# Closing stage of the mean layer rebuilt on a PSUM buffer per chunk, and two ScalarE steps of the embedding stage swapped

**Profile.** One profiled execution on the slowest core, in us unless ns is written; L12 is line 12 of the kernel. 1 busy time (PEld: TensorE's weight loads), 2 busy tenths in 40 slices (PEclk: granted clock), 3 DMA queues, 4 the chain that ended last, 5 costly groups with the idle time before them and its releaser, 6 DMA issues. The chain is left out here.

```text
span 5896.4 us, 92206 instructions
## 1 busy us (share of the span) xinstructions
PE 4214.6 (71%) x24069; PEld 3471.9 (59%) x24069; DVE 3755.6 (64%) x8396; ACT 1533.3 (26%) x2511; POOL 3623.3 (61%) x3663
## 2 busy tenths in 40 slices
PE   5999999999968888888856655555553333333793
PEld 3888888887658888888845555555532223222231
DVE  4999999998558888888884444444453333333573
ACT  3766667665221111111132000000010000000571
POOL 1677777775047777777504777777437777777003
PEclk8999999999979888888877677777775555555796
DMA  5433333333334444444353333333331111111243
GB/s 167 123 104 103 104 103 103 106 102 90 103 100 109 110 104 105 101 103 106 75 154 101 103 101 102 102 102 102 114 82 25 25 25 25 25 25 25 69 113 104
DMA packets 417573, 537.47 MB, mean 91 GB/s; under 512 B 200349, under 2 KB 289577, under 8 KB 417353
## 3 DMA queue, kind: packets, MB, share of 16 engines
q0 software_dynamic: 154912, 381.74, 23.8%
q1 hardware_dynamic: 262442, 152.99, 9.8%
HBM read 482.43 MB, written 58.81 MB: 92 GB/s over the span
## 5 line engine op out<-in xcount | busy, mean ns | idle before, releaser
L495 POOL DMA_INDIRECT l_rows<-tmp_tab,l_idx x2496 | 2524.6, 1011 | 869.9 <-issue 727.2
L1989 PE MATMUL l_psa<-l_sel,l_rows 128*128 128x128 f32 (+1 forms) x4992 | 1026.3, 384 | 1130.5 <-DMA l_rows<-tmp_tab,l_idx 1043.5
L1989 PEld LDWEIGHTS l_psa<-l_sel,l_rows 128*128 128x128 f32 (+1 forms) x4992 | 897.8, 253 | 1259.4 <-issue 857.6
L1899 DVE TENSOR_TENSOR acc<-acc,l_psa 128x256 f32 (+1 forms) x1664 | 583.9, 351 | 1304.5 <-PE l_psa L1989 1123.8
L1159 POOL DMA_INDIRECT l_rows<-tmp_tab,l_idx x832 | 890.9, 1071 | 301.7 <-issue 219.4
L793 PE MATMUL l_psw<-l_fw,l_ssp 128*128 128x256 f32 x3328 | 763.0, 383 | 0.0
L793 PEld LDWEIGHTS l_psw<-l_fw,l_ssp 128*128 128x128 f32 x3328 | 616.7, 190 | 153.0 <-issue 77.2
L1473 PE MATMUL l_psa<-l_sel,l_rows 128*128 128x128 f32 x3328 | 598.3, 308 | 34.7 <-DVE acc L1361 26.6
L1361 DVE TENSOR_TENSOR acc<-acc,l_psa 128x384 f32 x832 | 460.8, 554 | 169.3 <-issue 67.9
L1473 PEld LDWEIGHTS l_psa<-l_sel,l_rows 128*128 128x128 f32 x3328 | 501.3, 216 | 60.8 <-DVE acc L1361 36.2
L512 DVE TENSOR_TENSOR l_sel<-iota,rel 128x512 f32<-128x512 f32 x624 | 426.2, 684 | 26.4 <-issue 13.9
(11 more groups left out here) (308 smaller groups left out, 5579.6 us busy)
## 6 DMA issues: line engine op xcount, KB each, us to landing
l_rows<-tmp_tab,l_idx POOLq DMA_INDIRECT x3328
l_edge<-in_edge_t SPq DMA_DIRECT2D x104, 256.0 KB
tmp_x<-n_X SPq DMA_DIRECT2D x39, 512.0 KB
n_X<-in_x SPq DMA_DIRECT2D x26, 512.0 KB
tmp_tab<-n_O POOLq DMA_DIRECT2D x26, 512.0 KB
l_win<-tmp_att_tab SPq DMA_DIRECT2D x832, 8.0 KB
n_X<-tmp_x SPq DMA_DIRECT2D x26, 512.0 KB
l_lo_b<-tmp_lo_row SPq DMA_DIRECT2D x52, 256.0 KB
```

What stands on the lines that cost most here:

```text
L495: nc.gpsimd.indirect_dma_start(out=rows[r][:, t, :], out_offset=None, in_=table[:, :], in_offset=bass.IndirectOffsetOnAxis(ap=idx[q][:, j: ...
L1899: nc.vector.tensor_tensor(a, a, p, ALU.add).then_inc(added, 1)
L1989: last = nc.tensor.matmul(by_tile(b)[0:n, t, k * P:(k + 1) * P], rows[b][:, t, f:f + n], sel[b][:, t, :], start=True, stop=True)
```

**Old kernel.**

| | us |
|---|---|
| median of three runs | 5895.27 |
| lowest, highest | 5891.54, 5900.13 |
| profiled execution, first to last instruction | 5896.4 |
| PE busy | 4214.6 |
| DVE busy | 3755.6 |
| POOL busy | 3623.3 |
| ACT busy | 1533.3 |
| embedding stage, first chunk loaded to last table store issued | about 9 to 114 |
| closing stage of the mean layer, first DMA to the next phase's first instruction | 4227 to 4360 |

**Task.**

```python
h = jnp.maximum(_layernorm(x, axis=-1), 0.0)
x = x + _L0_gnn_ref(h, edge_index, edge_weight, edge_attr_64, ...)   # continuous filters
h = jnp.maximum(_layernorm(x, axis=-1), 0.0)
x = x + _L1_gnn_ref(h, edge_index, ...)                              # attention
h = jnp.maximum(_layernorm(x, axis=-1), 0.0)
x = x + _L2_gnn_ref(h, edge_index, L2_gnn_W, L2_gnn_b)               # mean over neighbours
h = jnp.maximum(_layernorm(x, axis=-1), 0.0)
x = x + _L3_gnn_ref(h, edge_index, L3_gnn_W1, ...)                   # two GCN convolutions
# mean layer: agg = segment_sum(h[col], row);  out = agg * inv_deg[:, None]
# GCN layer:  xw = x @ W1; out = segment_sum(dinv[s] * dinv[d] * xw[s], d), self loops included
```

**Change tried.** In the embedding stage ACT's step now does `relu` of chunk s-1 ahead of `copy_out` of chunk s-2. Nothing else changes there.

The closing stage of the mean layer is written anew:

- Each chunk has one PSUM buffer of 1024 columns out of four (`psU`), which holds in turn the sums turned back, the chunk turned over, the product (columns 0 to 255) and the table turned over (columns 512 to 1023). The pairs `psT` and `psO` and the copy to `stage` go; PE transposes straight from `acc`.
- The normalization moves from DVE to ACT (`Identity` with a scale and a bias), with the shift computed by a small DVE instruction.
- The two matmuls of 512 columns and DVE's multiply by `dinv_r` go. Instead PE turns the finished, scaled table chunk `O` over (`flip`, four transposes), and ACT copies it to `acc3` (`own_columns`).
- PE's step is turn of s-2, back of s, flip of s-3, product of s-2. ACT's is relu of s-2, normalize s-1, own columns of s-3, logarithm and exponential of s. DVE's is shift of s-1, residual and statistics of s, table of s-2. There are 16 steps in place of 15.
- The ring of `x` buffers has four places in place of three; SP issues the store of chunk n ahead of the load of chunk n+3.

```diff
@@ -453,10 +453,10 @@
                 def step(at):
                     if at(0):
                         nm.deviations(act, at(0))
+                    if at(1):
+                        nm.relu(act, at(1), mm_done)
                     if at(2):
                         copy_out(nc, act, ph, O, psO, at(2), mm_done, stored, o_done)
-                    if at(1):
-                        nm.relu(act, at(1), mm_done)
                 staggered(act, step, 2)
...
-def nodes_mean(nc, dram, sh, acc, dinv_r, acc3, inv, dinv_c):
-    AHEAD = 3
+def nodes_mean(nc, dram, sh, acc, acc3, inv, dinv_c):
+    DEEP = 4
     with Phase(nc, "n3") as ph:
-        nm = Norm(ph, sh, AHEAD)
         w = ph.sb("w", [P, KH, H3])
-        stage = pair_of(ph, "stage", [P, KH, CN])
+        X = [ph.sb(f"X{r}", [P, CT, D]) for r in range(DEEP)]
+        norm, hT = pair_of(ph, "norm", [P, CT, D]), pair_of(ph, "hT", [P, KH, CN])
         O = pair_of(ph, "O", [P, CT, H3])
-        psO = psum_pair(ph, "psO")
+        stats, mv = pair_of(ph, "stats", [P, CT, 6]), pair_of(ph, "mv", [P, CT, 2])
+        std, rstd, shift = (pair_of(ph, n, [P, CT]) for n in ("std", "rstd", "shift"))
+        ps = ph.ps("psU", DEEP * CT * D)
+        psU = [ps[:, r * CT * D:(r + 1) * CT * D] for r in range(DEEP)]
...
+        def unrolled(step):
+            for s in range(CHUNKS + 3):
+                step(*(s - j if 0 <= s - j < CHUNKS else None for j in range(4)))
+        def after(eng, sem, n):
+            if n > 0:
+                eng.wait_ge(sem, n)
...
-                    if n + AHEAD - 1 < CHUNKS:
-                        load(n + AHEAD - 1)
                     sp.wait_ge(x_done, n + 1)
+                    sp.dma_start(node_rows(dram["x3"], n), X[n % DEEP][:, :, :]).then_inc(x_stored[n % DEEP], 16)
+                    if n + DEEP - 1 < CHUNKS:
+                        load(n + DEEP - 1)
...
-                def step(at):
-                    if at(0):
-                        c = at(0)
-                        if not (isinstance(c.n, int) and c.n < 2):
-                            act.wait_ge(back_done, c.n - 1)
-                        for k in range(KH):
-                            last = nc.scalar.activation(stage[c.p][:, k, :], acc[:, k, bass.ds(c.n * CN, CN)], ACT.Copy)
-                        last.then_inc(staged, 1)
-                    if at(1):
-                        nm.relu(act, at(1), mm_done)
-                    if at(0):
-                        nm.deviations(act, at(0))
-                staggered(act, step, 1)
+                def relu(n):
+                    act.wait_ge(xT_done, n + 1)
+                    after(act, mm_done, n - 1)
+                    flat = hT[n % 2][:, :, :].rearrange("p k n -> p (k n)")
+                    for lo, hi in BANKS:
+                        last = nc.scalar.activation(flat[:, lo:hi], psU[n % DEEP][:, lo:hi], ACT.Relu)
+                    last.then_inc(hT_done, 1)
+                def own_columns(n):
+                    act.wait_ge(flipped, n + 1)
+                    nc.scalar.activation(acc3[:, n * CN:(n + 1) * CN], psU[n % DEEP][0:H3, CN:2 * CN], ACT.Copy).then_inc(copied, 1)
+                def normalize(n):
+                    act.wait_ge(shift_done, n + 1)
+                    after(act, xT_done, n - 1)
+                    for t in range(CT):
+                        last = nc.scalar.activation(norm[n % 2][:, t, :], X[n % DEEP][:, t, :], ACT.Identity,
+                                                    bias=shift[n % 2][:, t:t + 1], scale=rstd[n % 2][:, t:t + 1])
+                    last.then_inc(norm_done, 1)
+                def deviations(n):
+                    act.wait_ge(mv_done, n + 1)
+                    nc.scalar.activation(std[n % 2][:, :], mv[n % 2][:, :, 1], ACT.Ln,
+                                         bias=sh["eps"][:, 0:1]).then_inc(log_done, 1)
+                    act.wait_ge(log_done, n + 1)
+                    after(act, shift_done, n - 1)
+                    after(act, norm_done, n - 1)
+                    nc.scalar.activation(rstd[n % 2][:, :], std[n % 2][:, :], ACT.Exp, scale=-0.5).then_inc(std_done, 1)
+                def step(new, mid, old, last):
+                    if old is not None:
+                        relu(old)
+                    if mid is not None:
+                        normalize(mid)
+                    if last is not None:
+                        own_columns(last)
+                    if new is not None:
+                        deviations(new)
+                unrolled(step)
...
+                def shifts(n):
+                    dve.wait_ge(std_done, n + 1)
+                    after(dve, norm_done, n - 1)
+                    nc.vector.scalar_tensor_tensor(out=shift[n % 2][:, :], in0=mv[n % 2][:, :, 0], scalar=-1.0,
+                                                   in1=rstd[n % 2][:, :], op0=ALU.mult, op1=ALU.mult).then_inc(shift_done, 1)
...
-                def scaled(c):
-                    dve.wait_ge(mm_done, c.n + 3)
-                    wait_stored(dve, ph, o_stored, c)
-                    col = bass.ds(c.n * CN, CN)
-                    nc.vector.tensor_tensor(acc3[:, col], psO[c.p][0:H3, 512:512 + CN], dinv_r[:, col], ALU.mult)
-                    nc.vector.tensor_tensor(O[c.p][:, :, :], psO[c.p][:, 0:CT * H3].rearrange("p (t n) -> p t n", n=H3),
-                                            dinv_c[:, bass.ds(c.n * CT, CT)].unsqueeze(2).to_broadcast([P, CT, H3]),
...
+                def table(n):
+                    dve.wait_ge(mm_done, n + 1)
+                    after(dve, o_stored[n % 2], 16 * (n // 2))
+                    after(dve, flipped, n - 1)
+                    nc.vector.tensor_tensor(O[n % 2][:, :, :], psU[n % DEEP][:, 0:CT * H3].rearrange("p (t n) -> p t n", n=H3),
+                                            dinv_c[:, n * CT:(n + 1) * CT].unsqueeze(2).to_broadcast([P, CT, H3]),
                                             ALU.mult).then_inc(o_done, 1)
-                def step(at):
-                    if at(2):
-                        scaled(at(2))
-                    if at(0):
-                        residual(at(0))
-                        nm.normalize(dve, at(0))
-                staggered(dve, step, 2)
+                def step(new, mid, old, last):
+                    if mid is not None:
+                        shifts(mid)
+                    if new is not None:
+                        residual(new)
+                    if old is not None:
+                        table(old)
+                unrolled(step)
-                def unstage(c):
-                    pe.wait_ge(staged, c.n + 1)
-                    pe.wait_ge(o_done, c.n + 1)
+                def back(n):
+                    after(pe, copied, n - DEEP + 1)
                     for t in range(CT):
                         for k in range(KH):
                             col = t * D + k * P
-                            last = nc.tensor.transpose(psO[c.p][:, col:col + P], stage[c.p][:, k, t * P:(t + 1) * P],
+                            last = nc.tensor.transpose(psU[n % DEEP][:, col:col + P], acc[:, k, n * CN + t * P:n * CN + (t + 1) * P],
                                                        sh["ident"][:, :])
                     last.then_inc(back_done, 1)
-                def tables(c):
-                    pe.wait_ge(nm.hT_done, c.n + 3)
...
+                def turn(n):
+                    pe.wait_ge(norm_done, n + 1)
+                    for k in range(KH):
+                        for t in range(CT):
+                            j = k * CT + t
+                            last = nc.tensor.transpose(psU[n % DEEP][:, j * P:(j + 1) * P],
+                                                       norm[n % 2][:, t, k * P:(k + 1) * P], sh["ident"][:, :])
+                    last.then_inc(xT_done, 1)
+                def product(n):
+                    pe.wait_ge(hT_done, n + 1)
                     for t in range(CT):
                         for k in range(KH):
-                            nc.tensor.matmul(psO[c.p][:, t * H3:(t + 1) * H3], nm.hT[c.p][:, k, t * P:(t + 1) * P],
-                                             w[:, k, :], start=(k == 0), stop=(k == KH - 1))
-                    for k in range(KH):
-                        last = nc.tensor.matmul(psO[c.p][0:H3, 512:512 + CN], w[:, k, :], nm.hT[c.p][:, k, :],
-                                                start=(k == 0), stop=(k == KH - 1))
+                            last = nc.tensor.matmul(psU[n % DEEP][:, t * H3:(t + 1) * H3], hT[n % 2][:, k, t * P:(t + 1) * P],
+                                                    w[:, k, :], start=(k == 0), stop=(k == KH - 1))
                     last.then_inc(mm_done, 1)
-                def step(at):
-                    if at(0):
-                        unstage(at(0))
-                    if at(1):
-                        nm.transpose(pe, at(1))
-                        tables(at(1))
-                staggered(pe, step, 1)
```

(29 more changed lines are left out.)

43 lines of the change are left out of this document (23 added, 20 removed).

**Effect.** New time over old: 0.987, so faster.

The kernel after takes 5818.82 us (median of 4 runs, 5818.09 to 5824.33); the kernel before, on the same chip, 5893.41 (5888.99 to 5900.13). The ratio is 0.987, 95% interval 0.9858 to 0.9882: 74.6 us faster by the medians, where 69 were predicted. 5818.82 us lies inside the prediction's own range, 5815 to 5842. The profiled executions have spans of 5816.7 and 5896.4, so 79.7 less.

| stretch of the profiled execution | before | after | difference | predicted |
|---|---|---|---|---|
| start to end of the embedding stage | 122.8 | 102.7 | -20.1 | -18 |
| the five phases between, not touched | 4104.5 | 4100.3 | -4.2 | 0 |
| closing stage of the mean layer | 132.8 | 78.8 | -54.0 | -51 |
| the rest, not touched | 1536.3 | 1534.9 | -1.4 | 0 |

What follows compares the result with a forecast made beforehand. No engine was full; closed loops of waits between engines bounded the embedding stage and the mean layer's closing stage. Gains of 18 + 51 = 69 us off 5896.4 gave 5827.4, predicted as 5827; own range 5815 to 5842, 8-in-10 range 5812 to 5855.

Steps and rivals of the forecast that it cites:

- 18 taken and 19.0 worked out: Embedding stage: the swap's gain, 19.0 us from the last product's end, 18 us taken, bounds 12 to 20.
- the 1.4 us worked out: Embedding stage: copy, pair and normalize take 3.0 of 4.45 us, leaving 1.4 us to spare, so PE does not wait.
- Rival D: Embedding stage: the swap does nothing because the normalization becomes what the product waits for; 5845 us, chance .05.
- Long and short steps: Mean stage: a ReLU late behind the pair makes one step of 4.4 and one of 4.9 us; period 4.65.
- the 4.37 that was taken as DVE's least: Mean stage: DVE's load per chunk, 4.37 us, the period's lower bound if no engine waits for a queue.
- The 1.8 for a cold last product: Mean stage: 1.8 us added for the last product at 1.2 GHz, part of 4.3 us counted for the clock.
- The last chain: Mean stage: the way from the last residual to the end of the last table, 11.2 us with .2 for hand-offs.
- the long loop: Mean stage: turn of s-2 to turn of s, 8.4 us over two steps, or 4.2 a step.
- The bounds of 38 to 56: Mean stage: limits on the gain of 51 us, from periods between 4.37 and 5.5 us.
- Both are long done: Mean stage: back's wait for own columns of s-4 and the table's for the flip of s-2 were called already satisfied.
- Rival C: Mean stage: the table, flip, own columns, back round closes in one step of 13.2 us; 5925 us, chance .03.
- Rival A: Mean stage: PE stays at 1.2 GHz throughout, gaining a microsecond there; 5877 us, or 5852 if half the time; chance .10.

Runs made afterwards that it cites:

- e1: Kernel before with only the embedding stage's swap (ReLU ahead of the copy); 5878.47 us, ratio 0.9968.
- e5: Kernel before, embedding copy still ahead of the ReLU but of the chunk three steps old instead of two; 5882.95 us, ratio 0.9971.
- e9: Kernel before without the mean stage's two 512-column matmuls, DVE's multiply kept, own-edge sums left out; 5900.65 us, ratio 1.0002.
- e2: Kernel after with the embedding stage's old order, so the mean stage's rewrite alone; 5842.02 us, ratio 0.9897.
- e10: Kernel after with PE turning back the new chunk ahead of turning over the normalized one in the mean stage; 5839.5 us, ratio 0.9901.
- e8: Kernel after with three PSUM buffers instead of four in the mean stage and the flip ahead of the turning back; 5880.2 us, ratio 0.9967.
- e11: Kernel before with the 512-column matmuls kept on PE but nobody waiting for them, own columns not the reference's; 5883.65 us (single run).
- e3: Kernel after with own columns from two 512-column matmuls and DVE's multiply instead of flip and ACT's copy; 5843.75 us, ratio 0.9903.
- e6: Kernel after with the mean stage's product replaced by sixteen transposes of the same operand per chunk; 5821.65 us (single run).
- e4: Kernel after with the mean stage's normalization back on DVE in place of the shift; 5833.92 us, ratio 0.9884.

**Why the prediction was right, and where its sizes were off.**

**Embedding: mechanism right, 20.1 us for 18 taken and 19.0 worked out.** e1 and e5 both show that the ReLU was late because ACT's queue held a copy that waited for the running product. The period is 4.33, not 4.45: the transposes follow the product's start by 3.45, not 3.55. The normalization has less to spare than the 1.4 us worked out: it ends at 57.04 (55.44 + 1.60) and the transposes that need it start at 57.92 (53.59 + 4.33), .88 later. It took 1.60 for 1.38, and its chain began .31 behind the transposes, with the copy; PE still doesn't wait. The last product ends at 91.84, where 92.95 was worked out, though the third started at 45.81 for 45.63. Rival D falls with e1's 18.9 us. How well 18 was sized one pair of traces can't tell: the same code ends this stage at 119.8 to 122.8 us in the four kernels with the old order and at 102.4 to 104.1 in the eight with the swap or the lag, by the means 18.1 apart. And 1.7 us of the 20.1 are the clock in the last product, 5.41 us at a granted clock of .68 in before but 3.72 at 1.00 in e9, which has the same embedding code.

**Mean stage: mechanism right, 54.0 us for 51.** Long and short steps came as foretold, 4.85 and 4.2 for 4.9 and 4.4, because the ReLU stands behind the pair. From the first residual to the last table it is 68.7 for 71.3, and the terms went like this. Twelve steps at 4.53 are 1.4 us less than at 4.65; the short steps even lie under the 4.37 that was taken as DVE's least. The clock was 1.2 GHz until 4217 and again for 3 us from 4224.6, which made one residual wait 2.1 us: two steps of 5.89 and 6.34 for 4.85, together 2.5 us, just what was counted for it. The 1.8 for a cold last product did not come, it ran at full clock. The last chain took 11.8 for 11.2, because the normalization stands behind a ReLU on ACT, 1.39 us from the pair's start where .76 was counted; the sum of 8.4 us for the long loop left out the same ReLU. The bounds of 38 to 56 are not what 5.5 and 4.37 a step give, which is 40.7 and 54.3; 51 and 54.0 lie within either. The rebuilt stage measured 53.0 us shorter by the means (132.8, 132.5 and 130.8 in before, e1 and e5; 78.8 and 79.2 in after and e2). Own columns .58 for .59, normalization 2.07 for 2.08, DMA share .73 and .58 for .80 and .61. The flip was a little low: four transposes hold PE .47 us from their start to the product's (4237.57 - 4237.10), and are listed with .60, for .45 taken; inside the bounds.

**A step that held by less than it said.** "Both are long done", of the ring's two waits, was too sure. In the kernel after the own columns end at 4235.73 and the turning back that needs them starts at 4236.23: half a microsecond of room. e10 uses it up by moving one group of eight transposes, and e8 by one buffer less. Rival C was given .03; its mechanism is real, and it lies one line away, at 5.57 us a step in e10 and not at its 13.2.

**What the wide matmuls cost.** The prediction took the earlier trace rows's round as the pattern and called L2116's 1.93 to 2.65 us taken off, without saying that most of it was covered. e11 shows 12.7 us as their share of the path in the old loop. It didn't enter the sum, which was built from the new stage's own durations. In the new stage the same matmuls, with DVE's multiply and without the flip, cost 20.0 us (e3), since PE has hardly any idle time there to hide them.

**The clock.** Rival A (1.2 GHz through the stage) did not come: 1.00 from 4228 on. e6, with 36 transposes and nothing else per chunk on PE, has a granted clock of 1.00 over 55 us (PE busy 47.07 of it). The Trainium skill (TensorE: Matmul & The Clock Gate, section Part 4: PE-mode transpose) says that the full clock "doesn't engage for transpose-mode (it doesn't count as PE-busy the same way)". The transposes of this kernel disagree, as the prediction held; they are fp32, where the page's measurement was of bf16, and the profile lists them as MATMUL and doesn't show the mode in which they run.

**What stays open.** The phases between, which no edit touches, take 4098.4 to 4102.6 us in the eight kernels whose embedding stage has the swap or the lag, and 4103.4 to 4105.2 in the four that have the old one: 4.2 us of the 79.7 of the spans. Why they would be shorter was not tested; the untouched rest varies as much, 1534.9 to 1541.2, without such a pattern, and is where e10 differs from after by another 4.7 us. The mean stage's parts were tested by taking one at a time out of the new stage (e3 20.0 us, e4 11.2, e8 56.6); what each would give in the old stage, more PSUM buffers above all, was not, and the figures don't add up to the 54. An order that would bring the steps from 4.53 to DVE's 4.2 wasn't tried beyond e10; it would be 4 us, less than the intervals above can show.

**What to carry to other kernels.**

In an engine's queue an instruction that waits delays everything behind it, so put ahead of it whatever does not need the same event: one swap of two lines took about 19 us off its stage here (e1), and the wrong order on PE (e10) added 11.8. A ring of buffers must be judged by where its release stands in the releasing engine's queue, not by how many steps old it is. And before you count on removing TensorE work that lies beside other work, read the granted clock: in e9 the clock was .55 for .92 without that work, and the removal gave nothing.

**What the hardware did that was not expected.**

Taking matmuls away from a stage that waits on other engines made its clock worse: .55 for .92 over the same 90 us, with PE busy about as long (64.14 for 65.15 us), since the remaining instructions took longer: eight transposes from `stage` start to end in 1.94 us, for 1.06 (e9). Moving the same matmuls off the path kept .92 (e11). Transposes alone held 1.00 (e6). In the three-buffer kernel, whose PE waits 2.75 us a round, the clock was .50 for 36 us with residuals 10.59 us apart, and the two behind them, as it came up for 3 us, stand 9.7 and 10.3 apart, where 8.9 had been worked out. In the kernel after it fell to .50 once although PE had just been busy 6.56 of 7.60 us and had not been idle longer than .60 at a time.
